# TensorE's long loop over heads: two heads written out per turn instead of sixteen

## The chip, the cores and the metric

The kernel runs on one core of one Trainium2 chip. The metric is the device time of one execution in microseconds (us). A core has five engines that run their own instruction streams side by side and meet only at semaphores: TensorE (PE, with its weight loads PEld), VectorE (DVE), ScalarE (ACT), GpSimd (POOL) and SyncE (SP), which here issues the transfers. In the rows, PEldq, DVEq and so on stand for the sequencer of an engine, which runs its waits, register instructions and branches.

## The reference

One block of a network with adaptive layer norm, on x of 2 x 2048 x 256, all in float32. Cut to what matters:

```python
mod = (silu(c) @ wmod).reshape(2, 6, 1, -1)              # shifts, scales and gates
h = layernorm(x) * (1 + ca) + sa
x = x + ga * attn(h)                                     # below
h = layernorm(x) * (1 + cb) + sb
x = x + gb * ffn(h)                                      # silu(h W1) * (h W3), Hadamard, W2

def attn(x):                                             # 32 heads of 128
    h = rmsnorm(x)
    q, k, v = (silu(short_conv(h @ w)) for w in (wq, wk, wv))
    g = -exp(A_log) * softplus(h @ f_a @ f_b + dt_bias)  # decay of each channel
    beta = sigmoid(h @ b_w)
    # per head, over the 2048 positions t, on a 128 x 128 state:
    #   St = St * exp(g_t); err = k_t St
    #   St = St + beta_t * k_t (v_t - err); o_t = q_t St
    o = kda(l2norm(q), l2norm(k), v, g, beta)
    o = rms(o * sigmoid(h @ g_a @ g_b)) * onorm_w
    x = x + o @ wo
    return x + (silu(h2 @ w1) * (h2 @ w3)) @ w2          # h2 = rmsnorm(x)
```

## The kernel before

The kernel has three stages with a barrier between them. The first (up to about 240 us) makes the modulation, the two norms and the low-rank products. The second, from about 370 to 9131 us, is the recurrence over heads and positions, in chunks. The third (from about 9180 us) is the two feed-forward nets, as one loop over eight groups of 512 tokens.

The change touches the second stage. The positions are cut into NO = 8 blocks of 256, and in each block all HTOT = 32 heads are worked through, so that there are 256 steps. One step handles one head in one block: projections, convolution, norms, decays, the triangular products of a chunk level by level (levels 0 to 6), the inverse of the triangular matrix doubled level by level, the update of the head's state, and the output product, which is summed in two PSUM banks over the 32 heads. A step is software-pipelined: `step(i, par)` of an engine does the last part of head i, the middle of i+1 and i+2, and the first part of i+3 and i+4. On PE it ends with `project_z(i + 4)` (L559) and `z_product(4, i + 2)` (L628) and begins with `state(1, i)` (L683) and `level(6, i + 1)` (L596). `out_product(i)` (L710) stands once in each.

Every engine has its own `step` and runs it through the helper `loop`: four steps written out ahead, then a hardware loop over the 8 blocks (L457) and within it a hardware loop over the heads (L460). `turns` says how many steps are written out in the body of the inner loop, which then turns HTOT // turns times. DVE, ACT, POOL and SP use 2, since buffers alternate with the parity of the step. PE uses HTOT // 2 = 16, so that its inner loop turns twice in a block.

At the beginning of a block PE opens the two output sums (`open_out`, L715) after a wait for `ao_out`, and at its end closes them (`close_out`, L719); DVE then adds the sums to Y (L1461) and raises `ao_out`. Within a step everything is ordered by counting semaphores; all loads of weights and states go through SP's one queue (w_qkv, w_fb, w_gb, w_o, the row of beta, and the state of a head in and out).

Of the kernel before, what the change touches and what calls it, by code (L numbers as in the profile page):

```python
# [38 lines left out]
def adaln_kernel(nc, x, norm1_w, wq, wk, wv, conv_q, conv_k, conv_v, f_a, f_b, A_log, dt_bias,  # L39
# [3 lines left out]
    HTOT = A_log.shape[0]  # L43
# [14 lines left out]
    with ctx:  # L58
# [245 lines left out]
        with mid:  # L304
# [145 lines left out]
            hga_v = hga[:, :].rearrange("p (b s) -> p b s", b=B)  # L450
            Y_v = Y[:, :, :].rearrange("p k (b s) -> p k b s", b=B)

            def loop(eng, step, begin_block=None, end_block=None, turns=2):

                for i in range(-4, 0):
                    step(i, i % 2)
                with eng.Fori(0, NO) as o:  # L457
                    if begin_block:
                        begin_block(o)
                    with eng.Fori(0, HTOT // turns) as t:  # L460
                        for k in range(turns):
                            step(o * HTOT + t * turns + k, k % 2)
                    if end_block:
                        end_block(o)

            with nc.Block() as block:
                @block.sync
                def _(eng):
# [48 lines left out]
                    def step(i, par):  # L517
# [16 lines left out]
                        if on(i + 4):  # L534
                            load_beta(i + 4)

                    loop(eng, step)
                    eng.wait_ge(state_out, 16 * (HTOT + N_STEPS))
                    eng.wait_ge(state_in, 16 * (N_STEPS + 3))
# [9 lines left out]
                def _(eng):  # L549
# [167 lines left out]
                    def close_out():  # L717
                        for k in range(KD):
                            mm = eng.matmul(bank[AO0 + k][:, :], Am[6][HALF:, 0, :], masks[HALF:, 0:2, :], start=False, stop=True)  # L719
                        mm.then_inc(ao_mm, 1)  # L720
# [132 lines left out]

                    start_counts(eng, "pe")
                    eng.wait_ge(ready, N_READY)
                    loop(eng, step, begin_block, lambda o: close_out(), HTOT // 2)

                @block.scalar
                def _(eng):
# [250 lines left out]
                    eng.wait_ge(ready, N_READY)  # L1110
                    eng.preload_act_table_set(LN_EXP)
                    loop(eng, step)

                @block.gpsimd
# [626 lines left out]
```

## Time and profile before

| what | value |
|---|---|
| median of 3 runs | 10144.92 us (10144.78 to 10145.19) |
| profiled execution | 10145.19 us |
| its span, first to last instruction | 10143.4 us |
| PE busy | 9551.0 us, 94% |
| DVE, ACT, POOL busy | 7448.5, 6863.1, 3592.4 us |
| mean granted clock of TensorE | 0.973 |

The span is the time between the first and the last instruction of the profiled execution; 1.8 us of its time lie outside. Busy time is that of data instructions alone: a branch, a wait or a register instruction is not in it. The granted clock is the share of its full 2.4 GHz that TensorE was given; 0.50 is 1.2 GHz.

### The profile page before, as it was taken

Reading aid. Unit: us, or ns where it says so; the run is one execution under the profiler, and the core shown is the slowest. Engines: PE = TensorE matmul, PEld = TensorE weight load, DVE = VectorE, ACT = ScalarE, POOL = GpSimd, SP = SyncE. Lnnn points to the kernel's source line nnn. Section 1 sums busy time; section 2 is a strip of 40 time slices with the busy share of each in tenths; the row PEclk is TensorE's granted clock in tenths of the full one; section 3 lists DMA queues with packets and bytes.
Section 4 is the critical chain, followed back from the end, with each engine's and each line's share of the span. In section 5 each row is a group of like instructions: output and inputs, shape, how many; then the busy total and the mean of one; then the engine's idle time right before and its main releaser. Section 6 shows DMA issues by size and latency. Waiting matters only on the chain. (4 is left out here: it accounts for less than half of the span.)

```text
span 10143.4 us, 303836 instructions
## 1 busy us (share of the span) xinstructions
PE 9551.0 (94%) x104164; PEld 6538.4 (64%) x104164; DVE 7448.5 (73%) x13320; ACT 6863.1 (68%) x15797; POOL 3592.4 (35%) x5963
## 2 busy tenths in 40 slices
PE   4899999999999999999999999999999999996888
PEld 2566767677676766666767666676767666773333
DVE  2687878888788878787888878887888787882111
ACT  1677777777777777777777777777777777771111
POOL 0343434444344434443434434343444443440000
PEclk7899999999999999999999999999999999998999
DMA  1211111111111111111111111111111111111000
GB/s 29 50 38 35 37 35 36 36 35 38 35 37 36 36 36 36 36 37 35 37 35 37 36 34 38 35 37 35 36 36 35 36 36 35 38 35 33 8 8 12
DMA packets 513762, 347.45 MB, mean 34 GB/s; under 512 B 63136, under 2 KB 510752, under 8 KB 512816
## 3 DMA queue, kind: packets, MB, share of 16 engines
q1 hardware_dynamic: 511760, 328.31, 12.9%
q8 instruction: 902, 14.78, 0.6%
q0 software_dynamic: 1088, 4.26, 0.1%
q14 instruction: 12, 0.10, 0.0%
HBM read 289.94 MB, written 42.47 MB: 33 GB/s over the span
## 5 line engine op out<-in xcount | busy, mean ns | idle before, releaser
L1174 POOL TENSOR_TENSOR KB<-KB,tot 128x256 f32<-128x256 f32 x1290 | 1050.1, 814 | 4077.3 <-PE bank L601 4077.2
L1242 DVE SCALAR_TENSOR_TENSOR acc<-bank,hp,acc 128x510 f32<-128x510 f32 (+2 forms) x2331 | 1713.9, 744 | 76.5 <-ACT hnew L870 13.1
L554 PE MATMUL bank<-hn,w_qkv 128*128 (+1 forms) x3108 | 1527.7, 614 | 1.5 <-issue 1.5
L1349 DVE TENSOR_TENSOR invT<-invT,bank 64x128 f32<-64x128 f32 x2576 | 740.2, 287 | 541.3 <-PE bank L645 523.9
L1304 DVE COPY_PREDICATED BIG<-masks,bank 128x512 f32<-128x512 int32 x1032 | 1039.9, 1008 | 76.3 <-DVE BIG L1304 65.5
L887 ACT ACTIVATE Zm<-bank 64x128 f32<-64x128 f32 x2576 | 707.1, 274 | 519.2 <-PE bank L628 504.3
L628 PEld LDWEIGHTS bank<-invE,BIG 64*64 64x64 f32 x20624 | 702.6, 134 | 498.3 <-issue 436.1
L1316 DVE TENSOR_TENSOR QKF<-QKF,tot 128x512 f32<-128x512 f32 x1289 | 913.3, 709 | 16.3 <-PE bank L601 1.0
L645 PEld LDWEIGHTS bank<-invT,Zm 64*64 64x64 f32 x20608 | 707.7, 135 | 335.6 <-issue 287.0
L601 PE MATMUL bank<-QKF,KB 128*64 128x64 f32 x20640 | 886.9, 228 | 0.6 <-DVE QKF L1322 0.4
L653 PEld LDWEIGHTS bank<-ident,invT 128*128 128x128 f32 x5152 | 589.6, 141 | 431.6 <-DVE BIG L1304 271.7
L653 PE MATMUL bank<-ident,invT 128*128 128x128 f32 x5152 | 796.5, 277 | 72.9 <-DVE invT L1349 72.1
L645 PE MATMUL bank<-invT,Zm 64*64 64x32 f32 x20608 | 850.5, 223 | 0.8 <-issue 0.8
L628 PE MATMUL bank<-invE,BIG 64*64 64x32 f32 x20624 | 845.2, 222 | 1.6 <-DVE BIG L1304 1.5
L554 PEld LDWEIGHTS bank<-hn,w_qkv 128*128 128x128 f32 x3108 | 532.5, 191 | 410.5 <-issue 380.2
L601 PEld LDWEIGHTS bank<-QKF,KB 128*64 128x64 f32 x20640 | 708.3, 137 | 126.5 <-issue 88.1
L1375 DVE SCALAR_TENSOR_TENSOR z<-tg,bank 128x512 f32<-128x512 f32 x257 | 176.7, 687 | 644.0 <-PE bank L693 644.0
L1150 POOL TENSOR_TENSOR KB<-kk,a 128x256 f32<-128x256 f32 x258 | 282.0, 1093 | 941.8 <-PE bank L699 941.8
L869 ACT ACTIVATE acc<-bank,hp 128x512 f32<-128x512 f32 x777 | 531.4, 684 | 45.2 <-PE bank L554 23.9
L895 ACT ACTIVATE invE<-bank 128x256 f32<-128x256 f32 x1288 | 491.3, 381 | 70.6 <-PE bank L653 3.9
L710 PE MATMUL bank<-z,w_o 128*128 128x512 f32 x1024 | 507.8, 618 | 0.0
L1322 DVE TENSOR_SCALAR QKF<-QKF 128x512 f32<-128x512 f32 x774 | 488.6, 631 | 16.9
(205 smaller groups left out, 20308.8 us busy)
## 6 DMA issues: line engine op xcount, KB each, us to landing
bb<-beta_rows SPq DMA_DIRECT2D x520, 128.0 KB, 4.1
states<-StC SPq DMA_DIRECT2D x288, 128.0 KB, 1.9
w_qkv<-in_L_attn_wk_dram SPq DMA_DIRECT2D x260, 128.0 KB, 2.3
w_qkv<-in_L_attn_wq_dram SPq DMA_DIRECT2D x260, 128.0 KB, 2.3
w_qkv<-in_L_attn_wv_dram SPq DMA_DIRECT2D x260, 128.0 KB, 2.2
StA<-states SPq DMA_DIRECT2D x259, 128.0 KB, 2.1
w_o<-in_L_attn_wo_dram SPq DMA_DIRECT2D x257, 128.0 KB, 2.1
w_fb<-in_L_attn_f_b_dram SPq DMA_DIRECT2D x260, 64.0 KB, 3.9
```

What stands on the lines that cost most here:

```text
L554: mm = eng.matmul(rows(BK["proj_" + "qkv"[n_]]), w_qkv[:, n_, k, :], hn_v[:, k, :, cols], start=(k == 0), stop=(k == KD - 1))
L601: mm = eng.matmul(ps[rw, :, ch, h * (QUART // m):(h + 1) * (QUART // m), :], kb[:, ch, rw], QKF[par][:, :, ch, rw].rearrange("p f (n two m ...
L628: mm = eng.matmul(ps[rw, ch * HALF + h * QUART:ch * HALF + (h + 1) * QUART], Am[s][rw, ch, rw], src[rw, ch, h * QUART:(h + 1) * QUART], st ...
L645: mm = eng.matmul(ps[rw, ch * HALF + h * QUART:ch * HALF + (h + 1) * QUART], Zm[s][rw, ch, rw], invT[par][rw, ch, rw].rearrange("p (n two ...
L653: mm = eng.transpose(chains(BK[f"t{s}"])[:, ch, :], invT[par][:, ch, :], ident[:, :])
L869: eng.activation(acc[:, n_, :, :], chains(bk), ACT.Copy, scale=hp[par][:, n_ * KS + KS - 1:n_ * KS + KS])
L887: x_ = eng.activation(blocks(Zm[s][rw, :, rw], s)[:, :, :, 0, :], ps[rw, :, h * QUART:(h + 1) * QUART].rearrange("p c (n m) -> p c n m", m ...
L1174: eng.tensor_tensor(e_, e_, t_.to_broadcast([P, C, P // (2 * m), m]), ALU.mult).then_inc(ev[f"kb_mul{s}"], 1)
L1242: eng.scalar_tensor_tensor(dst, rows(bk)[:, :, 0:BLK - sh], hp[par][:, w_:w_ + 1], dst, ALU.mult, ALU.add).then_inc(ev[("tap_" if t_ < 2 e ...
L1304: eng.copy_predicated(dst, mk, ps).then_inc(ev[f"lvl_e{s}"], 1)
L1316: eng.tensor_tensor(o_, o_, t_.unsqueeze(1).to_broadcast([P, 2, C * P // (2 * m), m]), ALU.mult).then_inc(ev["qk_mul" if s < ROUNDED else ...
L1349: x_ = eng.tensor_tensor(o_, o_, ps[rw, :, h * QUART:(h + 1) * QUART].rearrange("p c (n m) -> p c n m", m=1 << s), ALU.subtract)
```

## The change

PE's inner loop over the heads gets a body of two steps, like that of the other engines, and turns 16 times in a block; before, it had a body of sixteen steps and turned twice. The parameter `turns` of the helper goes. The steps, their order and what they wait for stay the same.

```diff
-            def loop(eng, step, begin_block=None, end_block=None, turns=2):
+            def loop(eng, step, begin_block=None, end_block=None):
 
                 for i in range(-4, 0):
                     step(i, i % 2)
                 with eng.Fori(0, NO) as o:
                     if begin_block:
                         begin_block(o)
-                    with eng.Fori(0, HTOT // turns) as t:
-                        for k in range(turns):
-                            step(o * HTOT + t * turns + k, k % 2)
+                    with eng.Fori(0, HTOT // 2) as t:
+                        for par in range(2):
+                            step(o * HTOT + t * 2 + par, par)
                     if end_block:
                         end_block(o)
...
                     start_counts(eng, "pe")
                     eng.wait_ge(ready, N_READY)
-                    loop(eng, step, begin_block, lambda o: close_out(), HTOT // 2)
+                    loop(eng, step, begin_block, lambda o: close_out())
```

## Rows read from the trace of the kernel before

**Rows 1.** The page: span, busy time of the engines, and DMA queues (packets, MB).
```profile
span 10143.4 us, 303836 instructions
PE 9551.0 (94%) x104164; PEld 6538.4 (64%) x104164; DVE 7448.5 (73%) x13320; ACT 6863.1 (68%) x15797; POOL 3592.4 (35%) x5963
...
q8 instruction: 902, 14.78, 0.6%
```

**Rows 2.** Windows, thirteen steps of one half block.
```profile
core 0: us, PE busy (x) PEld busy (x) DVE busy (x) ACT busy (x) POOL busy (x), PEclk, DMA share, GB/s
...
979.60:1417.20 437.60, 430.86 (x5149) 307.19 (x5148) 362.05 (x651) 333.76 (x780) 181.12 (x299) 1.00 0.15 37
```

**Rows 3.** Line L460, the inner loop: ns min/median/max, first and last start.
```profile
L460 DVEq COMPARE_BRANCH  x128: 50/56/74, 438.6 to 9128.4; - x128
...
L460 ACTq COMPARE_BRANCH  x128: 40/45/45, 440.3 to 9130.0; - x128
...
L460 SPq COMPARE_BRANCH  x128: 40/45/55, 440.9 to 9130.4; - x128
...
L460 POOLq COMPARE_BRANCH  x128: 44/50/55, 443.0 to 9131.0; - x128
L460 PEldq FUSED_REGOPS  x16: 127/130/138, 372.0 to 8589.2; - x16
L460 PEldq ALU_OP  x16: 36/36/36, 912.0 to 9130.7; - x16
L460 PEldq COMPARE_BRANCH  x16: 79/2474/5816, 912.1 to 9130.8; - x16
```

**Rows 4.** Timeline of PE where two steps meet without a branch.
```profile
988.73 0.66 PE L628 MATMUL bank<-invE,BIG 64*64 64x32 f32 x16
989.31 0.71 PE L683 MATMUL bank<-U,KBt 128*128 128x128 f32 x4
```

**Rows 5.** Timeline of PE across the inner loop's branch at 912.1.
```profile
911.98 0.66 PE L628 MATMUL bank<-invE,BIG 64*64 64x32 f32 x16
918.37 1.19 PE L683 MATMUL bank<-U,KBt 128*128 128x128 f32 x4 [5.73 <-issue]
919.49 1.97 PE L596 MATMUL bank<-QKF,KB 128*64 128x128 f32 x8
```

**Rows 6.** Windows behind that branch.
```profile
912.00:918.00 6.00, 0.64 (x17) 0.52 (x16) 1.97 (x4) 0.55 (x2) 2.86 (x6) 0.93 0.41 63
918.00:921.40 3.40, 3.03 (x14) 2.50 (x14) 0.00 (x0) 0.00 (x0) 0.00 (x0) 0.50 0.03 5
921.40:924.80 3.40, 3.40 (x35) 2.69 (x35) 2.25 (x5) 3.17 (x10) 0.00 (x0) 0.50 0.00 0
924.80:928.20 3.40, 3.40 (x12) 1.75 (x11) 2.15 (x6) 0.87 (x3) 0.00 (x0) 0.61 0.02 5
928.20:931.60 3.40, 3.40 (x15) 1.75 (x13) 2.84 (x5) 2.99 (x7) 2.78 (x8) 1.00 0.08 22
```

**Rows 7.** DMA queues, 912.2 to 1460 us.
```profile
q8 instruction: 55, 0.90, 0.7%
```

**Rows 8.** DMA queues, 915.4 to 918.5 us.
```profile
q8 instruction: 1, 0.02, 1.9%
```

**Rows 9.** Line L1566, the loop of the last stage, PE's branch.
```profile
L1566 PEldq COMPARE_BRANCH  x8: 76/208/232, 9301.6 to 10137.7; - x8
```

**Rows 10.** DMA queues, 9301.6 to 10137.7 us, the only queue there.
```profile
q1 hardware_dynamic: 7392, 7.34, 2.9%
```

**Rows 11.** Windows, one turn of the loop at L1566.
```profile
9301.60:9421.00 119.40, 99.10 (x220) 42.38 (x220) 19.07 (x28) 23.32 (x32) 0.00 (x0) 0.91 0.03 9
```

**Rows 12.** Windows, the eight half blocks that begin with an inner jump.
```profile
912.10:1460.10 548.00, 534.32 (x6342) 380.90 (x6342) 443.69 (x798) 410.83 (x960) 222.18 (x371) 0.99 0.14 36
...
5297.50:5842.70 545.20, 532.10 (x6340) 379.61 (x6340) 443.93 (x798) 411.03 (x960) 222.77 (x372) 0.99 0.14 36
...
sum 4370.90, PE 4263.79 PEld 3041.50 DVE 3550.07 ACT 3287.38 POOL 1779.17; mean PE 532.97 PEld 380.19 DVE 443.76 ACT 410.92 POOL 222.40
```

**Rows 13.** Windows, the seven half blocks that begin with an outer jump.
```profile
1460.30:2009.80 549.50, 537.59 (x6344) 381.32 (x6342) 448.11 (x805) 411.02 (x960) 221.55 (x366) 0.99 0.14 36
...
sum 3846.00, PE 3769.01 PEld 2672.95 DVE 3134.77 ACT 2876.22 POOL 1547.82; mean PE 538.43 PEld 381.85 DVE 447.82 ACT 410.89 POOL 221.12
```

**Rows 14.** DMA queues, 918.5 to 922 us.
```profile
q8 instruction: 1, 0.02, 2.5%
```

**Rows 15.** DMA queues, 925.5 to 930 us.
```profile
q8 instruction: 1, 0.02, 1.4%
```

**Rows 16.** Timeline, the end of a block and the outer jump.
```profile
1462.67 1.29 DVE L1461 TENSOR_TENSOR Y<-Y,bank 128x512 f32 x2 [4.55 <-PE bank L719]
...
1466.10 3.77 PE L715 MATMUL bank<-masks,BIG 64*128 64x512 f32 x4 [3.58 <-issue]
```

## The prediction

> **What bounds the kernel now.** I read the page first, for one number: which engine fills the span. PE is busy for 9551 of 10143.4 us [rows 1], so whatever keeps PE from work is paid in full; the other engines have at least a quarter of the span to spare. The second view is the windows table over thirteen heads of the long loop: 437.60 us, all at a granted clock of 1.00, so one head (one `step`) takes 33.66 us, and PE is busy for 98% of it [rows 2]. 256 heads at that pace are 8617 us of the span. The third view is the one to look at for this change: the rows of the inner loop's own line, L460, where every engine's branch stands. DVE, ACT, POOL and SP each take it 128 times, at 45 to 56 ns. PE takes it only 16 times, and its durations run from 79 ns to 5816 ns [rows 3]. Eight of these are the fall-through at a block's end (79 ns) and eight are the jump back; since the median of the sixteen, 2474 ns, is the mean of 79 and 4868, the shortest jump takes about 4.87 us.
>
> The timeline shows what a jump back does. Where no branch lies between two heads, PE's L628 starts at 988.73 and the next head's L683 at 989.31, 0.58 us later [rows 4]. Across the branch at 912.1 the same pair starts at 911.98 and 918.37, so 6.39 us apart: 5.81 us are lost, and the releaser is "issue", which means that no other engine was waited for [rows 5]. Then comes a second loss. In the windows behind the stall the granted clock is 0.50, the 1.2 GHz level, from 918.0 to 924.8, partly in the next window, and back at 1.00 (2.4 GHz) from 928.2 on; what PE did before the clock fell was nothing, for nearly 6 us [rows 6].
>
> **What the stall is.** The DMA view of the same half block has 55 packets of queue q8, kind "instruction" [rows 7], of 14.78 MB / 902 = 16.4 KB each [rows 1]. So PE's program is streamed in blocks of 16 KB, and a head is about 54/16 = 3.375 blocks long (I take one of the 55 for a block fetched ahead). After the branch one block is fetched between 915.4 and 918.5 and PE starts again just then, at 918.37 [rows 5, 8]: the stall is the fetch of the loop's beginning, which the sequencer no longer holds, since 54 blocks have gone through it.
>
> Not every jump does that. The loop at L1566 in the last stage turns eight times and jumps back in a median of 208 ns [rows 9]. From its second turn to its end q8 does not appear in the DMA view at all: hardware_dynamic is the only queue [rows 10]. That body is held and is jumped into for 0.2 us. It has 220 matmuls [rows 11], against 5149/13 = 396 in a head [rows 2], so it is some 0.56 x 3.375 = 1.9 blocks long.
>
> **The change part by part.** It adds and removes no matmul, no wait and no transfer of data. It replaces a body of sixteen heads, turned twice a block, by a body of two heads, turned sixteen times.
> - *Back edges.* Inner ones taken: before 1 in each of 8 blocks, so 8; after 15 in each, so 120. That is 112 more. The 7 outer ones remain.
> - *Price of one that misses.* The eight half blocks that begin with an inner jump take 4370.90 us together, 546.36 on average [rows 12]; sixteen heads at 33.66 are 538.56. The price is 7.80 us, with the loop's bookkeeping in it. The stall is the larger part of it, the low clock the rest. The shortest half block gives 545.20 - 538.56 = 6.64 us, the longest 548.00 - 538.56 = 9.44 us [rows 12]. All these jumps lie at the same place in a head as the new ones will, so the same DMAs of SP are about. I take the mean, and keep 6.64 and 9.44 as bounds for a mean over 112.
> - *Outer edges.* The seven half blocks that begin with an outer jump average 3846.00 / 7 = 549.43 us, 10.87 us over sixteen heads [rows 13]. They have close_out and open_out in them as well. In the likeliest case nothing changes there.
> - *Register work.* Iteration's bookkeeping on PE is an ALU_OP of 36 ns and a FUSED_REGOPS of 130 ns beside the branch [rows 3]; 112 times 0.17 is 19 us of the sequencer, already inside the price of a miss.
> - *Other engines.* Their loops are unchanged. They wait for PE during each stall, and have room to catch up: DVE is busy 362 of 437.60 us [rows 2].
>
> **Does the new body's beginning stay held?** This decides everything. Two heads are 2 x 3.375 = 6.75 blocks. The loop does not begin at a block's edge: behind the branch, the first two fetches, within 915.4 to 922, are the target's block and the one after it [rows 8, 14], and the next, which I read as the sign that PE's program went over into its second block, comes between 925.5 and 930 [rows 15]. A fetch began at least 3.3 us after it was called for (branch 912.1, fetch after 915.4), so the crossing was by about 926.7, some 8 us after the restart and mostly at half clock. A block lasts 10 us at full clock, so less than half a block was left of the first: the body touches 8 blocks, and the block ahead is fetched too. To jump back without a fetch the sequencer must hold 9 blocks. What the trace proves held is the loop of L1566: 1.9 blocks, touching 2 or 3, with one ahead 3 or 4. What it proves not held is 54. Every capacity from 4 to 8 blocks gives a miss at each of the 120 jumps, only 9 or more gives a hit. The rows leave the capacity open between; that nine blocks are more than twice what any loop here shows held is why I put the weight on the miss, as a judgement.
>
> The Trainium skill, "Advanced Engine Details and Errata", section "ISA Cache", gives 128 KB for TensorE in lines of 16 KB. By an estimate from that page's size alone, two heads (6.75 x 16.4 = 110 KB) would fit and the time would be rival B's; by its eight lines against the nine blocks counted above, it would be the sum below. No row here shows the capacity.
>
> **Sum.** 10145.19 (the profiled execution; its span is 10143.4, and 1.8 us lie around it) + 112 x 7.80 = 873.6 gives 11,018.8 us; the median of the runs shown is 0.3 us lower, so 11,018 (+8.6%).
>
> **Rivals.**
> - *B, the body stays held* (faster). For it: two heads are 6.75 blocks long, and a held loop costs 0.2 us a turn. Against it: the count of nine. Place: PE's inner jump; it decides if the start block is still there at the branch. Then 8 x 7.80 = 62 us go, the new turns cost 120 x 0.21 = 25 us at most and nothing where PE still has queued work (the last L628 of a head is queued when the branch comes [rows 5]), and the outer jumps find their target too. There the DVE reads the finished sums up to 1463.96 and PE starts L715 at 1466.10 [rows 16], so some 2 us each are surely saved, and up to the clock's share more: 7 x 4 = 28 us. Total 65 to 90 us less: about 10,065 us. The page of the Trainium skill named above speaks for this rival by its size and against it by its lines.
> - *C, some jumps miss.* The block ahead of the last is called for only about 0.5 block (5 us or less) before the jump. If the old block is lost only when the new one lands, part of the jumps still find it. At half of them: 10145 + (60 - 8) x 7.8 = 10,551 us, still slower; it falls below no change only if fewer than 8 of 120 miss.
>
> **How the numbers follow.** Miss at every jump 0.84, C 0.05, B 0.11. The likeliest case runs from 10145 + 112 x 6.64 = 10,889 to 10145 + 112 x 9.44 = 11,202 us. This holds more than 8 in 10 of all, so the range is 10,885 to 11,205, and the other two cases lie outside. Slower by over 0.2% (20 us, about what a measurement of this kernel tells from no change): 0.88; faster 0.11; within 0.2% 0.01.
>
> **What would show it.** In the changed kernel's L460 rows PE's branch should stand 128 times with a median near 5.3 us; q8 should carry about 128 x 9 + 40 = 1190 packets (if held blocks are not fetched again after the miss, only some 300 with the same stalls); the heads should come in pairs, one 33.66 us after its neighbour and the next about 33.66 + 7.8 = 41.5 us; the mean granted clock should fall from 0.973 to about 0.93. Wrong for B: a median of 0.2 us at L460 and some 30 packets in q8. Wrong in size: pairs of heads outside 74 to 77 us, for instance if the clock, asked to come back 120 times instead of 8, stayed low for longer.

## The result, and the profile after

The changed kernel takes 10885.4 us (median of 4 runs, 10841.0 to 10916.4) against 10144.9 us, a ratio of 1.0727 with a 95% interval of 1.0689 to 1.0765: slower by 7.3%, where 8.6% was forecast. By the ratio that is 10,882 us, just under the lower end of the range; the median lies on it. The direction is right and the size is not, and the profile shows that the size came about in another way than forecast. Note the spread, too: 75 us between the runs of a kernel that differs in nothing but the length of a loop's body from one with a spread of 2.3 us over its own 4 runs (12 and 13 us over the 13 runs that stand beside two groups of the experiments).

The page of the changed kernel: PE's share fell from 94% to 90% with the same 104,164 matmuls [rows 1], and queue q8 carries fewer blocks than before, not more.

```profile
span 10877.7 us, 304396 instructions
...
PE 9747.3 (90%) x104164; PEld 6683.4 (61%) x104164; DVE 7445.6 (68%) x13320; ACT 6861.0 (63%) x15797; POOL 3575.2 (33%) x5963
...
q8 instruction: 852, 13.96, 0.6%
```

The rows of L460, PE's branches at the inner loop (ns min/median/max), the counterpart of [rows 3]. The median is 6.5 us where 5.3 was expected. Some of the jumps are far shorter, as the next view shows.

```profile
L460 PEldq COMPARE_BRANCH  x128: 76/6468/7842, 442.8 to 9865.6; - x128
```

The timeline of PE at two neighbouring jumps. A jump whose target is still held is called a hit here, one whose target has to be fetched a miss. The first, at 663.1, costs next to nothing; the one after it, at 730.7, costs 6.84 us before L683 can start.

```profile
663.01 0.65 PE L628 MATMUL bank<-invE,BIG 64*64 64x32 f32 x16
663.85 0.68 PE L683 MATMUL bank<-U,KBt 128*128 128x128 f32 x4 [0.19 <-issue]
...
730.58 0.66 PE L628 MATMUL bank<-invE,BIG 64*64 64x32 f32 x16
738.08 1.20 PE L683 MATMUL bank<-U,KBt 128*128 128x128 f32 x4 [6.84 <-issue]
```

The windows of the turns that follow these two jumps and the next (the columns are those of [rows 2]):

```profile
663.10:730.70 67.60, 66.38 (x797) 47.31 (x797) 55.75 (x101) 51.32 (x120) 27.88 (x48) 1.00 0.13 35
730.70:806.70 76.00, 68.11 (x801) 48.78 (x801) 55.81 (x101) 51.42 (x120) 27.92 (x47) 0.96 0.13 33
806.70:882.00 75.30, 67.77 (x799) 48.46 (x796) 55.69 (x101) 51.38 (x120) 27.82 (x47) 0.95 0.13 33
```

A turn of two heads after a hit takes 67.6 us, 0.3 us over twice 33.66; after a miss 75 to 76 us and more. Counted over the whole trace by the duration of the branch, 86 of the 120 inner jumps miss and 34 hit. The excess of each turn over 67.32 us averages 9.04 us behind a miss (7.68 to 11.56), with a mean stall of 6.67 us, and 0.33 us behind a hit. In the kernel before the eight misses cost 7.79 us with a stall of 5.39 us. The difference of the two spans closes with that:

| term | us |
|---|---|
| misses, 86 x 9.04 - 8 x 7.79 | +715 |
| hits, 34 x 0.33 | +11 |
| seven outer jumps, 12.10 instead of 11.14 us each | +7 |
| sum | +733 |
| difference of the spans, 10877.7 - 10143.4 | +734 |

So two questions are open: why some jumps hit, and why a miss is dearer.

### The profile page after: what moved, and what is told of

The parts are those of the page before. It is cut to its first block and busy times, and to the rows that moved or that the text cites. A ratio compares the mean times of both kernels' runs of the same rounds, so it can differ in the third digit from the quotient of the medians.

```text
span 10877.7 us, 304396 instructions
## 1 busy us (share of the span) xinstructions
PE 9747.3 (90%) x104164; PEld 6683.4 (61%) x104164; DVE 7445.6 (68%) x13320; ACT 6861.0 (63%) x15797; POOL 3575.2 (33%) x5963
## 5 line engine op out<-in xcount | busy, mean ns | idle before, releaser
L554 PE MATMUL bank<-hn,w_qkv 128*128 (+1 forms) x3108 | 1571.2, 629 | 1.5 <-issue 1.5
L683 PE MATMUL bank<-U,KBt 128*128 128x128 f32 x2052 | 401.7, 324 | 638.2 <-issue 637.7
L929 ACT ACTIVATE BIG<-bank 64x512 f32<-64x512 f32 x257 | 151.8, 591 | 1076.5 <-PE bank L596 1076.5
L683 PEld LDWEIGHTS bank<-U,KBt 128*128 128x128 f32 x2052 | 305.2, 214 | 692.5 <-issue 687.3
```

The lines of the kernel that those rows point to most:

```text
L554: mm = eng.matmul(rows(BK["proj_" + "qkv"[n_]]), w_qkv[:, n_, k, :], hn_v[:, k, :, cols], start=(k == 0), stop=(k == KD - 1))
L683: mm = eng.matmul(half(BK[f"S{s_}"], 0)[:, b, :], KBt[:, ch, :], U[:, ch, :], start=True, stop=True)
```

## The experiments

All timings are medians; counts of misses, stalls and prices are those of the one profiled execution of each kernel. "Loop" is PE's inner loop. The kernel before, run beside each group, took 10146.1 to 10146.6 us. Two means are used. The first moves the loop against the 16 KB blocks by idle semaphore increments in PE's program ahead of it, where PE waits for other engines. The second changes the length of the body. How many jumps miss can be read from q8 alone: the shift of 130 below, where none does, has 16 packets, and each miss costs nine more (in the changed kernel (852 - 16) / 9 = 93, the 86 inner jumps and the 7 outer ones). So one lost block has the eight blocks of the body and the one ahead fetched anew, and a hit fetches nothing, not even the ninth block.

### Shift by 80 and by 130

```diff
                     start_counts(eng, "pe")
+                    for _ in range(80):          # 130 in the second run
+                        eng.sem_inc(waited, 1)
                     eng.wait_ge(ready, N_READY)
```

> The changed kernel with 80 idle semaphore increments put into PE's program before the long loop, where PE waits for other engines anyway; they only shift the place of the loop against the 16 KB blocks, so that about 165 instructions, some 6 us, of the body lie in its last block instead of about 90. Theory R (nine blocks are needed, and whether the block ahead of the last is called for before the jump is a race): the call always comes first, so all 120 inner jumps miss, PE's branch at L460 has no short taken ones, and the stall is the 5.4 us of the kernel before because the block ahead has landed by then: 10145 + 112 x 7.8 = 11,018 us. Rival M (misses have nothing to do with the place, 34 of 120 jumps hit by the state of the DMA queues): about 10,880 us and 86 misses as in the changed kernel.

> The same with 130 idle increments, so that by my count the body touches seven blocks and with the one ahead needs eight. Theory R with a capacity of eight blocks: no inner jump misses, the branch at L460 takes about 0.23 us 120 times, queue q8 carries some 20 packets instead of 852, the outer jumps hit as well, and the time is 10,055 to 10,080 us. Rival M: about 10,880 us. Rival S (the store holds fewer than eight blocks when one ahead is counted, and the hits of the changed kernel are of another kind): all 120 miss, 11,018 us.

Measured: 10125.1 us for shift 80 (ratio 0.9978, 0.9969 to 0.9988) and 10085.7 us for shift 130 (0.9940, 0.9923 to 0.9957), against 10146.6 us. PE's branches at the outer (L457) and the inner loop (L460) and q8, of shift 80 and then of shift 130:

```profile
L457 PEldq COMPARE_BRANCH  x8: 67/4823/6089, 1453.4 to 9108.8; - x8
...
L460 PEldq COMPARE_BRANCH  x128: 76/208/225, 440.9 to 9108.6; - x128
...
q8 instruction: 78, 1.28, 0.0%
```

```profile
L457 PEldq COMPARE_BRANCH  x8: 67/209/209, 1454.9 to 9075.2; - x8
...
L460 PEldq COMPARE_BRANCH  x128: 76/208/229, 442.2 to 9074.9; - x128
...
q8 instruction: 16, 0.26, 0.0%
```

Every inner jump now takes 0.21 us, and with shift 130 the outer ones as well. That the shift decides refutes theory M: nothing of the data, the waits or the queues changed. But the expectation for shift 80 was wrong by the whole effect. I had put the beginning of the loop some 104 instructions ahead of a block's edge. The two runs bracket it: with a shift of 80 the inner jump's target has passed the edge and the outer one's, some 12 instructions earlier (the trace has 10), has not. So in the changed kernel the loop begins 68 to 80 instructions ahead of the edge. A turn has 1729 of PE's instructions in the trace and is 6.75 blocks long, so a block holds 256, and the turn ends 113 to 125 instructions into its eighth block.

Shift 130 also has the lowest median of the study, though the body of 32 steps and shift 105 below lie within 7 us of it. What its outer jumps still cost shows in the timeline: they fetch nothing, but PE waits for DVE to empty the sums, and its L715 then takes 3.78 us where L719 with the same four matmuls took 1.98.

```profile
1455.12 1.98 PE L719 MATMUL bank<-masks,BIG 64*128 64x512 f32 x4
...
1457.26 1.28 DVE L1463 TENSOR_TENSOR Y<-Y,bank 128x512 f32 x2 [4.55 <-PE bank L719]
1458.60 3.78 PE L715 MATMUL bank<-masks,BIG 64*128 64x512 f32 x4 [1.50 <-DVE Y L1463]
```

### Body of 4 and of 32 steps

```diff
-                    loop(eng, step, begin_block, lambda o: close_out(), HTOT // 2)
+                    loop(eng, step, begin_block, lambda o: close_out(), HTOT // 8)   # HTOT for 32 steps
```

> The kernel before with a body of 4 steps on PE, so 13.5 blocks long and turned eight times in a block of positions. Theory R: 7 x 8 = 56 inner jumps, all miss (the body is longer than any capacity from 8 to 13 blocks), at 7.8 us each: 10145 + 48 x 7.8 = 10,519 us. Rival P (each miss of a short body costs what it costs in the changed kernel, where the stall is 6.5 us and the price 9.4): 10145 + 56 x 9.4 - 8 x 7.8 = 10,609 us.

> The kernel before with a body of 32 steps on PE, so that the inner loop turns once and no inner jump is taken; the 7 outer ones stay. If the price of 7.8 us belongs to the jump: 10145 - 8 x 7.8 = 10,083 us. If the half blocks are long for another reason (state loads, the output sums): 10,145 us, no change.

Measured: 10562.6 us (1.0416, 1.0399 to 1.0434) and 10092.0 us (0.9949, 0.9933 to 0.9966). PE's inner branch with 4 steps, and its outer one with 32:

```profile
L460 PEldq COMPARE_BRANCH  x64: 79/5262/7117, 509.2 to 9542.6; - x64
```

```profile
L457 PEldq COMPARE_BRANCH  x8: 67/6181/7552, 1450.4 to 9073.9; - x8
```

The price belongs to the jump: without the eight inner ones 54.6 us are gone of the 62 expected, most of the rest going to outer jumps that now stall for 6.4 us on average instead of 5.0. With 4 steps all 56 jumps miss, at 8.37 us each, between the two theories' 7.8 and 9.4. They are of two kinds: at 15 of them two blocks are fetched together behind the branch, with a stall of 6.60 us on average, and at 41 one is, with 5.19 us.

### Shift by 45

> The changed kernel with 45 idle increments ahead of the loop. A shift of 80 made every inner jump a hit, so the loop begins at most 80 instructions ahead of a block's edge; with 45 it still begins ahead of it, touches eight blocks, and some 160 instructions of it lie in the last (about 115 in the changed kernel). Theory R (the ninth block, the one ahead, is called for some 100 instructions after the last block is entered, and takes the start block's place at the call): the call now always comes before the jump, so all 120 inner jumps miss, with the stall of 5.4 us of the kernel before, since the block ahead has landed: 10146 + 112 x 7.8 + 7 x 1 = about 11,025 us. Rival M (where the loop lies only adds up to fewer misses the further it is shifted): between the changed kernel's 10,885 and the 10,125 us of shift 80.

Measured: 11082.4 us (1.0914, 1.0896 to 1.0933). It is the slowest kernel of the study, 1000 us above the one that differs from it by 85 idle increments. The inner branch and q8:

```profile
L460 PEldq COMPARE_BRANCH  x128: 79/5462/7511, 441.1 to 10120.8; - x128
...
q8 instruction: 1158, 18.97, 0.7%
```

(1158 - 16) / 9 = 127: all 120 inner and 7 outer jumps miss. This is the case that the prediction took for the changed kernel, at 8.78 us a miss instead of 7.8 in the profiled execution, which with 11135.5 us lies 53 us above the median. The clock is low for 10.1 us of a turn instead of 8.5. The mean stall of 5.75 us is that of a mixture: at 37 jumps two blocks are fetched together behind the branch, with a stall of 6.70 us and a price of 10.27; at the other 83 the fetch of the block ahead began earlier, and they have 5.32 and 8.12 us.

### Shift by 178 and by 155

> 178 idle increments (45 of them in the first stage, where PE waits as well). The loop then touches eight blocks again, but only about 40 of its instructions lie in the last. Theory R: the jump comes before the call for the ninth block, all or nearly all of the 120 inner jumps hit at 0.2 us, though eight blocks are touched: 10,085 to 10,135 us, by how the outer jumps fare. Rival N (a hit needs seven blocks and one ahead, the mixed case of the changed kernel has another cause): most jumps miss, 10,880 us or more.

> The changed kernel shifted by 155 increments (45 of them in the first stage). The two runs with shift 80 and 130 put the loop's beginning 68 to 80 instructions ahead of a block's edge in the changed kernel, so here 169 to 181 ahead, with only 12 to 24 instructions in the last block (35 to 47 at shift 178, where 56 of 120 jumps missed). Theory R: the jump comes within a microsecond of entering the last block, before the ninth block can be called for, so no inner jump misses though eight blocks are touched: 10,090 to 10,130 us, the outer jumps deciding between the ends. Rival N (with eight blocks touched about half of the jumps miss whatever the count in the last): about 10,560 us.

Measured: 10562.7 us (1.0408, 1.0391 to 1.0426) and 10526.7 us (1.0382, 1.0358 to 1.0406). Queue q8 of shift 178, then of shift 155:

```profile
q8 instruction: 547, 8.96, 0.4%
```

```profile
q8 instruction: 466, 7.63, 0.3%
```

By the branches' durations 56 and 46 of the 120 inner jumps miss, and (547 - 16) / 9 = 59 and (466 - 16) / 9 = 50 agree with 3 and 4 outer ones on top. "Nearly none" was wrong both times, and rival N's 10,560 us for shift 155 lies only 33 us off. What holds is the order, which between 46 and 56 rests on one profiled execution each and on medians 36 us apart: with 12 to 24 instructions in the eighth block 46 miss, with 35 to 47 56, with 113 to 125 (the changed kernel) 86, with 158 to 170 all 120. At shift 178 the sequence of jumps has a pattern: within a block of positions a miss is followed by a hit every time, and a hit mostly by a miss. After a miss PE runs through blocks as they arrive, and the call for the ninth comes too late to beat the jump; after a hit, with no fetch under way, it mostly comes in time. That reading was not tested; the call itself stands in no row, only the fetch that follows it.

### Control: the kernel before with the 130 increments

> Control: the kernel before, its body of sixteen steps untouched, with the 130 idle increments. Theory R: no body of 54 blocks is held wherever it begins, and the increments lie in idle time: 10,146 us, within 10 us (the outer jumps may cost 1 us more or less each). Rival I (the increments themselves, by shifting PE against the other engines, gained what shift 130 gained): about 10,086 us.

Measured: 10155.8 us (1.0009, 1.0000 to 1.0019). The increments bring nothing by themselves; if anything they cost 10 us, and those lie in the jumps: inner and outer together 153 us over the plain heads, instead of 140.

### Body of 8 steps

> The kernel before with a body of 8 steps on PE: 3 x 8 = 24 inner jumps, all misses. About 170 instructions lie in the last block, so the block ahead has landed before the jump, and theory R gives the price of the kernel before: 10146 + 16 x 7.8 = 10,271 us. If instead every miss of a shorter body cost the 9.0 us of the changed kernel: 10146 - 62 + 24 x 9.0 = 10,300 us.

Measured: 10248.2 us (1.0098, 1.0081 to 1.0115), below both expectations. The branch:

```profile
L460 PEldq COMPARE_BRANCH  x32: 79/3716/5517, 645.3 to 9242.1; - x32
```

24 misses at 7.35 us, with a mean stall of 4.41. So a miss has no fixed price. It goes with where the fetch of the block ahead stands when the branch comes. Here it starts 1.2 to 1.4 us before the branch at 17 of the 24, and 13 of these have the shortest stalls, 3.5 to 4.3 us; in the kernel before it starts between 0.6 us before and 0.2 us behind it, and the stall is 5.4 us; in the changed kernel 1.9 us or more behind it, together with the target's own, and the stall is 6.7 us. Earlier is not cheaper still: at 45 jumps of shift 45 it starts 2 to 4 us before the branch, and the stall is 5.26 us. At the 13 short ones the target's own fetch starts 1.3 us behind the branch instead of 2.7 to 3.0; why is not shown. The DMA view of the changed kernel has both in one window, 731.0 to 735.5, where [rows 8] has one fetch:

```profile
q8 instruction: 2, 0.03, 4.7%
```

### Idle time without a fetch

```diff
                         if on(i + 2):
                             z_product(4, i + 2)
+                        if not isinstance(i, int) and par == 1:
+                            for _ in range(30):
+                                eng.sem_inc(waited, 1)
...
                     start_counts(eng, "pe")
+                    for _ in range(95):
+                        eng.sem_inc(waited, 1)
                     eng.wait_ge(ready, N_READY)
```

> A kernel whose jumps all hit (shift 95, seven blocks touched) and whose PE program has 30 idle increments behind the last matmul of every second step, 0.15 us each, so that PE stands still for about 4.5 us, less what is queued, with no fetch of code at all. Question: is the part of a miss's price beyond the stall the idle engine's clock? If it is: 120 turns and 8 block ends at 4.0 us and 0.4 us per microsecond of low clock (8 to 10 us of it), together 7.2 to 8 us: 10,086 + 128 x 7.5 = about 11,045 us, granted clock 0.93 to 0.94. Rival F (the rest belongs to the fetching: later blocks arrive late behind a miss): the clock does not fall, 4.0 us a turn, about 10,600 us.

Measured: 11033.4 us (1.0872, 1.0854 to 1.0890), granted clock 0.928. The inner branch and q8, PE's first matmuls behind one of the idle stretches, and the windows there:

```profile
L460 PEldq COMPARE_BRANCH  x128: 76/208/230, 447.9 to 10020.7; - x128
...
q8 instruction: 79, 1.29, 0.1%
```

```profile
972.66 1.19 PE L683 MATMUL bank<-U,KBt 128*128 128x128 f32 x4 [4.75 <-issue]
```

```profile
972.00:976.00 4.00, 3.33 (x18) 2.81 (x20) 0.00 (x0) 0.07 (x1) 0.00 (x0) 0.50 0.00 0
976.00:980.00 4.00, 4.00 (x41) 2.86 (x39) 3.15 (x7) 3.57 (x11) 0.00 (x0) 0.82 0.00 0
980.00:984.00 4.00, 4.00 (x23) 2.29 (x23) 3.93 (x7) 3.40 (x10) 2.97 (x8) 1.00 0.10 31
```

No code was fetched at the inner jumps (the 79 packets are the 16 and seven outer jumps at nine), PE stood still for 4.75 us, and each turn became 7.66 us longer, with 8.8 us of it at the 1.2 GHz level. The price beyond the idle time is 2.9 us here, without a fetch, and 7.79 - 5.39 = 2.4 us at a miss of the kernel before: that part is the low clock and not the fetching. The total met the expectation with help: the outer jumps missed, at 14.8 us each, which I had not counted. Why they missed here and not at shifts 105 and 130 is not shown.

### Shift by 105

> The changed kernel shifted by 105 increments: the loop begins 25 to 37 instructions behind a block's edge and the block of heads with its opening 12 less, so inner and outer jumps should all hit as with shift 130. Theory R: 10,086 us within 6 us, PE's branch at the outer loop 0.21 us, some 16 packets in q8. Rival E (shift 130 sat on a lucky place): the outer jumps miss, 10,105 to 10,130 us.

Measured: 10092.2 us (0.9946, 0.9930 to 0.9963); outer branches 0.21 us, q8 16 packets. The gain of shift 130 is no lucky place.

```profile
L457 PEldq COMPARE_BRANCH  x8: 67/209/209, 1453.7 to 9078.2; - x8
```

## Why the prediction was wrong, point by point

- **What bounds the kernel, and what a jump back is:** right. The stall at L460 is a fetch of code, it is paid in full by PE, and a low clock follows it. Shift 130 and the body of 32 steps show the first, the idle increments the last.
- **"Does the new body's beginning stay held?"** This is the step that failed. The count of blocks was right: the body touches eight, the one ahead is a ninth, and eight is what is held. Seven touched and one ahead never missed (shifts 80, 105, 130), eight touched and one ahead always missed once the ninth had been called for (shift 45). The Trainium skill, "Advanced Engine Details and Errata", section "ISA Cache", gives 128 KB for TensorE and lines of 16 KB, which makes eight by an estimate from these two figures. The runs agree: with eight blocks in all 0 of 120 inner jumps missed, with nine 46 to 120. Wrong was the sentence that every capacity from 4 to 8 blocks gives a miss at each of the 120 jumps. It takes for granted that the ninth block is called for before the jump. Rival C named a race and got a chance of 0.05. A race is what happened, with 86 misses where it took 60, but not C's: it had the old block lost when the new one lands, and at all 86 misses the fetch of the ninth block starts 1.9 us or more behind the branch, so the old block was given up before anything had come in its place. The 34 hits cost the sum (120 - 86) x 7.8 = 265 us.
- **The place of the loop in its first block:** "less than half a block" was right and too coarse. The true 68 to 80 instructions put the end of the body near the point from which the race is decided. How many instructions lie in the last block is the number that mattered. Rival C had it, at about half a block against the true 113 to 125 of 256 instructions; the argument for the miss made nothing of it.
- **The price of a miss:** 7.80 us was mis-sized; it measured 9.04, inside the bounds of 6.64 and 9.44. That the new jumps lie "at the same place in a head" was true of the data's DMAs and not of the code's: the block ahead and the target are fetched together, and the stall is 1.28 us longer. This gave back 86 x 1.24 = 107 us. Sum with both corrected, and the 11 and 7 us of the hits and the outer jumps: 10145.2 + 873.6 - 265 + 107 + 18 = 10,879 us, the changed kernel's profiled execution. So two errors of opposite sign left the result at the range's edge.
- **Outer edges, register work, other engines:** right in size (+7 us, and 0.33 us a hit with the bookkeeping in it).
- **What would show it:** the 1190 packets and the median of 5.3 us belong to the case in which all miss; shift 45 has 1158 and 5.46. The changed kernel's 852 and 6.47 already told that it was not this case.
- **Rival B** was right about another place of the same program. Its 65 to 90 us of gain measured 61 at shift 130. The 0.17 us that each held jump costs is not hidden (120 of them are 20 us of its estimate of at most 25), and the outer jumps save 2.2 us each, 8.95 instead of 11.14 us.

What stays open is what makes the call for the block ahead. It is not a fixed number of instructions behind the edge, since with 12 to 24 of them in the last block 46 of 120 jumps still lost their target.

## What to carry to other kernels

When a hot loop's program is about as long as the engine's instruction store, count blocks, not bytes: blocks touched from where the body begins, and one ahead. One block too many cost this kernel up to 9.1% against the version with the long body, and some hundred idle instructions (105 or 130) ahead of the loop, in time that the engine waits anyway, made it 0.6% faster than that version. Before pricing a stall of TensorE, look at the granted clock behind it: 4.75 us without work cost 7.7.

## What the runs showed of the hardware that was not expected

- A jump back within the held blocks costs PE 0.17 us of the span a turn, although matmuls are queued: 67.48 us a turn against 67.32.
- The same stretch of program, run again and again in one execution, hits 34 times and misses 86 times. The spread of 75 us between the runs of the changed kernel is not shown to come from that: the four runs of shift 45, where in the profiled one every jump misses, spread over 77 us, those of shift 130 over 9 us.
- Code that is held is not fetched again. The 1729 instructions of the loop turned 128 times with 16 fetches in the whole kernel.
